# An offset row added by accumulating DMA, a feed-forward chunk placed ahead of the router, and expert loads moved from ACT's queue to SP's

**Trace summary.** How to read it: one execution, slowest core, us unless ns; L and a number is a source line. 1 busy time by engine, 2 the same in 40 slices (tenths; PEclk the granted TensorE clock), 3 DMA queues, 4 the chain that set the end, 5 groups by cost and what they waited for, 6 DMA issues and landing times.

```text
span 908.3 us, 12851 instructions
## 1 busy us (share of the span) xinstructions
PE 849.1 (93%) x3908; PEld 595.2 (66%) x3908; DVE 375.2 (41%) x1361; ACT 293.0 (32%) x693; POOL 176.1 (19%) x202
## 2 busy tenths in 40 slices
PE   7999997999998999999959999989989999999994
PEld 6787784556555667667647888755746666666652
DVE  3799986251112222222246766658111111111127
ACT  2777763221101221221214555532012222222220
POOL 4111101122000222222121010012103333333221
PEclk9999999999999999999979999999799999999998
DMA  7466563503001110112056474400001111111126
GB/s 199 103 191 193 157 221 123 189 0 119 1 0 41 35 35 24 35 36 75 18 138 194 151 228 142 155 21 1 24 6 47 42 46 47 41 47 47 42 64 202
DMA packets 49163, 79.13 MB, mean 87 GB/s; under 512 B 5734, under 2 KB 31852, under 8 KB 49100
## 3 DMA queue, kind: packets, MB, share of 16 engines
q1 hardware_dynamic: 21552, 31.42, 12.0%
q10 hardware_dynamic: 21644, 31.40, 10.4%
q0 software_dynamic: 5904, 15.50, 5.8%
HBM read 65.43 MB, written 12.87 MB: 86 GB/s over the span
## 4 chain that ended last, share of the span: by engine, by line
PE 76%; DVE 3%; issue 2%; DMA 2%; ACT 2%; ACTq 1%; POOL 0%; SPq 0%; DVEq 0%; POOLq 0%
PE ps L1147 25%; PE ps L1162 13%; PE ps L1096 9%; PE ps L1074 6%; PE ps L1033 4%; PE ps L1170 4%; PE ps L918 2%; PE ps L970 2%; PE ps L995 2%; PE ps L1001 1%; PE ps L1049 1%; DMA work<-returned 1%; PE ps L1131 1%; PE ps L961 1%; PE ps L948 1%
## 5 line engine op out<-in xcount | busy, mean ns | idle before, releaser
L1147 PE MATMUL ps<-expert_weights,work 128*128 x616 | 232.6, 527 | 1.1 <-issue 0.9
L1147 PEld LDWEIGHTS ps<-expert_weights,work 128*128 128x128 f32 x616 | 114.2, 193 | 85.1 <-issue 54.5
L1162 PE MATMUL ps<-expert_weights,work 128*128 x532 | 128.2, 383 | 1.6 <-ACT work L821 1.6
L1162 PEld LDWEIGHTS ps<-expert_weights,work 128*128 128x128 f32 x532 | 99.1, 190 | 39.3 <-issue 25.3
L1779 POOL DMA_INDIRECT returned<-work,ints x56 | 55.2, 986 | 280.5 <-PE ps L1131 228.1
L821 ACT COPY work<-ps 128x512 f32<-128x512 f32 x56 | 32.8, 585 | 211.7 <-PE ps L1170 211.7
L1639 DVE TENSOR_TENSOR work<-work,ps 128x512 f32<-128x512 f32 x35 | 24.1, 687 | 134.8 <-PE ps L1147 134.8
L1636 DVE SCALAR_TENSOR_TENSOR work<-ps,work 128x352 f32<-128x352 f32 x42 | 24.5, 584 | 87.6 <-ACT work L814 66.9
L1726 POOL TENSOR_TENSOR x_stream<-x_stream,layer_constants 112x256 f32<-112x256 f32 x32 | 25.0, 780 | 182.1 <-DVE expert_weights L1320 170.9
L1770 POOL DMA_INDIRECT work<-xn_rows,ints x41 | 39.9, 972 | 104.6 <-PE ps L1131 73.8
L1624 DVE COPY work<-ps 128x256 f32<-128x256 f32 x56 | 23.8, 424 | 82.2 <-PE ps L1162 82.2
(11 more groups left out here) (297 smaller groups left out, 1287.2 us busy)
## 6 DMA issues: line engine op xcount, KB each, us to landing
expert_weights<-in_L_ffn_W_dram ACTq DMA_DIRECT2D x24, 512.0 KB, 4.8
work<-in_ctx_dram SPq DMA_DIRECT2D x32, 336.0 KB
expert_weights<-in_L_ffn_w_eDF_dram ACTq DMA_DIRECT2D x14, 704.0 KB, 5.0
expert_weights<-in_L_ffn_w_eFD_dram ACTq DMA_DIRECT2D x7, 640.0 KB, 6.9
xn_rows<-expert_weights ACTq DMA_DIRECT2D x32, 112.0 KB, 1.9
work<-returned SPq DMA_DIRECT2D x16, 224.0 KB, 3.2
expert_weights<-mask_rows SPq DMA_DIRECT2D x16, 164.1 KB, 3.6
work<-returned SPq DMA_DIRECT2D x16, 112.0 KB, 3.1
```

The source lines that it names most:

```text
L1147: ins = mm(ps[:, 2 * half + h, 0:l.FH], m.gT[:, u % 2, k], w.rearrange("p a f -> p (a f)"), start=(k == 0), stop=(k == KD - 1))
L1162: ins = mm(ps[:, 7, 0:D], m.midT[0:r, c], w, start=(c == 0), stop=(c == l.FC - 1))
```

**Timings so far.**

- median of 3 runs: 916.05 us (915.63 to 919.41)
- the profiled execution: 910.04 us
- its span, first to last instruction: 908.3 us
- mean granted TensorE clock: 0.975
- busy: PE 849.1 us (93%), DVE 375.2 (41%), ACT 293.0 (32%), POOL 176.1 (19%)

**Computes.**

```python
x = x + tanh(g_xattn[0]) * L0_xattn(layernorm(x), ctx, mask, ...)   # ends in a layernorm with gain ln_p_g, offset ln_p_b
x = x + tanh(g_ffn[0])   * L0_ffn(layernorm(x), ...)                # router, 8 experts (top 1), shared expert, F = 704
x = x + tanh(g_xattn[1]) * L1_xattn(layernorm(x), ctx, ...)         # ends in a product with w2 and an offset w2_b
x = x + tanh(g_ffn[1])   * L1_ffn(layernorm(x), ...)                # router, 8 experts (top 2), shared expert, F = 512
```

**Patch.** Three edits. (1) In POOL's attention body the add L1726 becomes a DMA from POOL that adds the offset row into x where it lies; POOL waits for it one body later and then signals `xb_ready`. Two semaphores, for even and odd b, count the landings. (2) On PE and on ACT `first_chunk` moves up within its body: on PE ahead of the router's product, behind the cross-attention product of b = i - 1; on ACT ahead of the copies of the turned probabilities (b = i), the logits and the queries, behind L716. (3) Experts 4 to 6 of layer 0 are loaded from SP, behind the shared expert's weights.

```diff
+            a.xb_in0 = both_layers("a_xb_in0", l, 16 * NB // 2)
+            a.xb_in1 = both_layers("a_xb_in1", l, 16 * NB // 2)
...
             def experts(l):              # SP
                 load_shared(sp, l)
+                if l.n == 0:
+                    for e in range(4, E - 1):
+                        load_expert(sp, l, 4 * e, m.weights_in)
...
                         nc.scalar.activation(a.xn[0:T, b % 2], tile_of(xs, b), ACT.Identity,
...
+                    if 0 <= i - DRAIN < l.FC:          # ACT, body
+                        first_chunk(l, i - DRAIN)
                     b = i
                     if has(b):
                         act.wait_ge(a.pT_done.sem, a.pT_done.at(b + 1))
...
                         ins.then_inc(a.q_ready.sem, 1)
-                    if 0 <= i - DRAIN < l.FC:
-                        first_chunk(l, i - DRAIN)
                 loop(body)
...
                 nc.scalar.copy(m.midT_s[0:r, c], ps[0:r, 1, 0:GN]).then_inc(m.up_copied.sem, 1)
-                if l.n == 0 and c in (1, 3, 5):
-                    load_expert(act, l, 4 * (4 + c // 2), m.weights_in)
...
                         ins.then_inc(a.cross_done.sem, 1)
+                    if 0 <= i - DRAIN < l.FC:          # PE, body
+                        first_chunk(l, i - DRAIN)
                     b = i - 5
...
                         ins.then_inc(a.pT_done.sem, 1)
-                    if 0 <= i - DRAIN < l.FC:
-                        first_chunk(l, i - DRAIN)
                 loop(body)
...
                         pool.wait_ge(a.xt_ready.sem, a.xt_ready.at(b + 1))
-                        g_.tensor_tensor(tile_of(xs, b), tile_of(xs, b), offset[0:T], ALU.add
-                                         ).then_inc(a.xb_ready.sem, 1)
+                        pool.dma_start(xs[0:T, b], offset[0:T], accum_op=ALU.add
+                                       ).then_inc((a.xb_in0, a.xb_in1)[b % 2].sem, 16)
+                    b = i + 2
+                    if has(b):
+                        xb_in = (a.xb_in0, a.xb_in1)[b % 2]
+                        pool.wait_ge(xb_in.sem, xb_in.at(16 * (b // 2 + 1)))
+                        pool.nop(nofuse=True).then_inc(a.xb_ready.sem, 1)
                     if 0 <= i - DRAIN < l.FC:
                         middle(l, 0, i - DRAIN, 0)
```

**After the run.** Change in run time: -1.5%.

The changed kernel takes 902.41 us (median of 4 runs, 901.21 to 905.71); the kernel before took 916.08 beside it (915.63 to 919.41). The ratio is 0.9849, its 95% interval 0.9814 to 0.9883: 13.7 us faster, where 15.0 were forecast. The profiled execution took 902.40 us with a span of 900.7, against 910.04 and 908.3: only 7.6 us less. That these two differences disagree has to be explained too.

The account below looks back on a forecast made before the run. DVE was taken to pace layer 0's attention, ACT's loads and copies to hold PE in its last bodies, PE to pace layer 1. 2.8 + 11.0 + 1.2 = 15.0 us off the median 916.05 gave 901, range 897 to 908.

Parts of the forecast that it names:

- The contention (2.8 us): Layer 0's attention: without POOL's add beside it, DVE's L1329 is 0.35 us shorter in 8 bodies on the path, 2.8 us.
- the issue holds DVE as the add did: Rival (15%), layer 0: the DMA's issue on POOL slows DVE's L1329 like the add; 2.8 us missing, 904 us.
- Layer 0's last bodies (11.0 us): Chunk ahead of the router and loads from SP shorten the end of layer 0's attention by 11.0 us.
- the cycle of 3.75 us: Last bodies: chunk 3.12 to 3.16, copy 0.53 and about 0.1 for two releases make 3.75 us per chunk.
- the last bodies don't close up: Rival (12%): DVE sets the pace or the clock still falls; 8.4 in place of 11.0, layer 1's 1.2 gone; 905 us.
- issues, clock and order: Split of layer 0's 11.0 us: loads' issues 2 x 2.5, PE's clock 2 x 1.7, the order the rest.
- Loads and stores collide: Rival (8%), layer 0's last bodies: expert loads run beside row stores that ACT waits for; 1 to 3 us, 903 us.
- Layer 1's last bodies (1.2 us): The cycle falls from 4.71 to 3.75 us in the two last cycles, part given back: 1.2 us, bounds 0 and 1.9.
- The start of layer 1 (0, at most 3.5 us): First add of layer 1 is used 4.33 us after its start: costs 0 at 3.5 us landing, 3.5 us at 7.8.
- The landing beyond 9.1 us: Rival (6%), slower: in layer 1 each us of landing beyond 9.1 costs one us in some 13 bodies; 926 at 11 us.
- a landing beyond 9 us: Listed among the signs that the forecast is wrong; the layer is not named.
- An issue that waits for DVE: Second way to the late landing, the SWDGE trap: descriptors can't be written during DVE's 2-port modes; 2.16 us are covered.

Follow-up runs that it names:

- e6_add_late: The changed kernel with POOL's add in place of the DMA, in layer 0 held back until DVE's last scalar_tensor_tensor of the body before is done; 900.48 us.
- e4_no_dma: The changed kernel with the POOL part undone: the add is a POOL instruction again, chunk order and loads stay as changed; 905.03 us.
- e2_chunks_only: The kernel before with the moved first_chunk alone, on PE and ACT; expert loads still issued by ACT; 908.56 us.
- a_again: The changed kernel, unchanged, profiled a second time; median 901.31 us.
- e8_no_product: The changed kernel in which POOL leaves out the product of gate and up for chunks 0 to 4 of layer 0, for timing alone; 900.43 us.
- b_again: The kernel before, unchanged, profiled a second time; median 916.77 us.
- e3: The kernel before with the loads alone: experts 4 to 6 loaded from SP, chunks where they were; 907.48 us.
- e5: The changed kernel with the DMA add in layer 0 alone; in layer 1 POOL adds again; 901.45 us.
- e1_dma_only: The kernel before with the adding DMA alone, chunks and expert loads where they were; 911.35 us.

**Why the prediction was right, point by point.**

**The contention (2.8 us): right in mechanism and size.** L1332 is at 485 ns in all 16 bodies, and from one L1332 to the next DVE takes 6.81 us in eight bodies in which it took 7.16 before: the 8 x 0.35 of the forecast. PE's waits for L721 fell from 4.9 to 1.2 us (about 2 was forecast), and the part is worth 2.8 to 3.0 us. The rival that the issue holds DVE as the add did is out: the issue is even longer than the 0.58 us assumed (0.82) and lies right on L1332. e6_add_late shows the cause by itself.

**Layer 0's last bodies (11.0 us): right in mechanism, mis-sized by 1.3.** Measured 9.7 us (e4_no_dma). By the terms of the sum, e4_no_dma has 17.4 us from the end of chunk 1 to the end of chunk 5 where 27.3 stood and 15.9 were forecast; chunk 1 ends 0.6 us earlier (0.3 forecast), and 0.8 us come back behind the last chunk (0.7 forecast): 9.9 + 0.6 - 0.8 = 9.7. The term that was off is the cycle of 3.75 us, made of PE's chunk and ACT's copy alone: Silu and the copy stand behind L721, which waits for DVE, and POOL's product, which now falls onto DVE's small operations, stretches that chain by up to 0.85 us. This is the part of the rival "the last bodies don't close up" that came true. The changed kernel takes 17.5 us there, and without the products 16.3 are left. Its cycle is then 3.96 us, still over 3.75: a chunk takes 3.25 us where the forecast took 3.12 to 3.16 (its own have 3.27), and the releases take about 0.2 where it took 0.1. The split of the term was wrong too: issues, clock and order are not three prices that add up. Loads alone give 8.5 (8.4 forecast), order alone 7.2, both 9.7, so behind the loads the order is worth 1.1 us and not 2.6.

**Loads and stores collide: not in this kernel.** ACT waits for no store in the changed kernel's last bodies of layer 0, with the loads on SP's queue. With the loads on ACT's queue and the chunks closer, one store is waited for 3.70 us (e2_chunks_only). So the third part of the change is also what makes the second one safe.

**Layer 1's last bodies (1.2 us): about 0.7.** From chunk 0 to chunk 3 it takes 14.45 us in place of 15.15, and the fourth column is 124.1 to 124.6 us in six of the seven profiles with the new order (125.3 in a_again), against 125.1 to 125.3 in the four with the old.

**The start of layer 1 (0, at most 3.5 us): 0 to 0.8.** DVE does wait for the landing. The first add landed 5.1 us after its start, 0.8 us beyond the 4.33 that were covered, so by the prediction's own line 0.8 us was the price.

**The landing beyond 9.1 us: not where it counts.** In layer 1, for which the point of 9.1 us was worked out, no landing of the changed kernel's first profile takes more than 7.0 us, and the period did not move. One landing lies beyond it, 10.9 us, that of the first add of layer 0, while the program's first loads still run (DMA busy 0.82 of 18 to 29 us); there DVE wants the signal five bodies later. The prediction named a landing beyond 9 us as a sign of being wrong without saying in which layer. An issue that waits for DVE, its other way to a late landing, doesn't show either: the longest issue took 1.00 us, against 2.16 that were covered.

**The sum, and where it was taken off.** 2.8 + 9.7 + 0.7 = 13.2 us by stages; 13.7 by the medians. The lower end of the forecast's own range doesn't follow from its terms: 3.5 in place of 2.8 and 1.9 in place of 1.2 take off 1.4 us more, which gives 899.6 and not 898; the measured 902.41 lies above both. Taking the forecast off the profiled execution (910.04) would have given 895, which only e8_no_product's profile came near. The first profile of before was a quick one: its third stage, which the change hardly touches, took 308.46 us at a clock of 0.98, b_again's took 314.02 at 0.96. In the pair of first profiles the touched stages gained 12.4 and 0.6 us, the third and the fifth lost 7.3 and 0.7, and the start-up gained 2.6: together the 7.6 us. The 7.3 us go with 30.4 us at 1.2 GHz in place of 13.7; that the median of before is met by executions like b_again, and not like its first profile, is what made it right to take the gain off the median.

**What stays open.** Nearly all kernels whose last bodies close up show lower clock some 43 to 45 us behind the first shared product (changed, a_again, e2, e3, e4, e5, e6), and so does b_again, which doesn't close up; before, e1_dma_only and e8_no_product don't show it there. Whether closing up brings that stretch on was not settled; it would give back some 4 us of the gain in the third column (312.5 in a_again against 308.5 in the first profile of before).

**What to carry to other kernels.**

Cut both profiles at the same instructions and compare stage by stage: here a touched stage repeats to 0.25 us, while whole times of one kernel differ by more than the parts of the change are worth. Before an operation is moved to a DMA because it disturbs a neighbour, try a wait that moves it out of the neighbour's way; it was as good here. When a wait in a chain is removed, look at which operation of a third engine falls onto the chain in its new place, and don't add up the prices of edits that remove the same wait.

**What the hardware showed that was not expected.**

A GpSimd product of 128x448 held a DVE tensor_scalar of 5 columns from 0.17 to 0.90 us, more than the add of 112x256 cost the full-size scalar_tensor_tensor (0.48 to 0.83). The accumulating DMA of 112 KB in SBUF took 0.80 to 1.00 us of POOL per issue and 2.8 to 10.9 us to land (median 3.9), and its issue did not lengthen the DVE instruction beside it. PE fell to 1.2 GHz in the middle of a dense stretch in one profile of the kernel before (0.83 on the mean from 210 to 220 us) and not in the other (1.00).
